# Score matmuls of an attention kernel issued by pairs of heads, with the masks head by head in turn

### Which function is being tuned?

```python
q = q * f; k = k * f                                   # rotary factor
att = jnp.einsum('bhqd,bhkd->bhqk', q, k) * (1.0 / math.sqrt(HD))
att = jnp.where(causal, att, jnp.finfo(att.dtype).min)
y = jnp.einsum('bhqk,bhkd->bhqd', softmax(att), v) @ W_proj.T + b_proj
x = layernorm(x + y)
top_vals, top_idx = jax.lax.top_k(x @ Wr + br, 2)      # expert layer
h = relu(x @ W1[e] + b1[e]); y_e = h @ W2[e] + b2[e]
x = layernorm(x + sum of gate[e] * y_e)
```

### Which lines change?

Max fills come in pairs n and n + 1, one in each half of the array. TensorE issues the exponential fill k, then the scores of both max fills, then the exponential fill k + 1, then the masks of the two fills in turn. Where a fill has two heads, the scores go head by head of the two fills in turn, and the masks of the first heads come before the scores of the second. The values come behind the first pair of a group instead of behind its third fill (groups of two fills keep their place). Both max fills of a diagonal pair are released with their last masks. The start-up fills take the same order.

```diff
--- before.py
+++ after.py
@@ -112,7 +112,6 @@
 INVERSE_STD = [(3, 11), (0, 6)]
 NORMALISE = [(0, 1), (0, 7)]
 LAG = 2
-VALUES_AFTER = 2
 
 RING_MAX = 3
 RING_EXP = 3
@@ -986,8 +985,22 @@
 
     @block.tensor
     def _(pe):
-        def fill_max(b, q, n):
+        def max_scores(b, q, n, place):
             i, piece, heads, k0, w = MAX_FILLS[n]
+            u = 4 * b + q
+            h = heads[place]
+            rows = slice(HALF * (h % 2), HALF * (h % 2) + SHIFT_ROW)
+            return pe.matmul(ring_max[n % RING_MAX][:, place * w:(place + 1) * w],
+                             q_st[rows, q, h // 2, P * i:P * (i + 1)], k_st[rows, q, h // 2, k0:k0 + w],
+                             start=True, stop=k0 + w < P * (i + 1))
+
+        def max_mask(n, place, f):
+            i, piece, heads, k0, w = MAX_FILLS[n]
+            rows = slice(HALF * (heads[place] % 2), HALF * (heads[place] % 2) + HALF)
+            return pe.matmul(ring_max[n % RING_MAX][:, (place + 1) * w - P:(place + 1) * w], mask_l[rows, f, :],
+                             mask_r[rows, f, :], start=False, stop=f == 1)
+
+        def max_free(b, q, n):
             u = 4 * b + q
             if n == 0:
 
@@ -997,19 +1010,35 @@
             if not (isinstance(u, int) and u == 0 and n < RING_MAX):
 
                 pe.wait_ge(max_taken, taken_before(u, n, RING_MAX))
+
+        def fill_max_pair(b, q, n):
+
+            i, piece, heads, k0, w = MAX_FILLS[n]
             diag = k0 + w == P * (i + 1)
-            for place, h in enumerate(heads):
-                out = ring_max[n % RING_MAX][:, place * w:(place + 1) * w]
-                r = HALF * (h % 2)
-                rows = slice(r, r + SHIFT_ROW)
-                last = pe.matmul(out, q_st[rows, q, h // 2, P * i:P * (i + 1)], k_st[rows, q, h // 2, k0:k0 + w],
-                                 start=True, stop=not diag)
-                if diag:
-
-                    for f in range(2):
-                        last = pe.matmul(out[:, w - P:w], mask_l[r:r + HALF, f, :], mask_r[r:r + HALF, f, :],
-                                         start=False, stop=f == 1)
-            last.then_inc(max_full, 1)
+            max_free(b, q, n)
+            for place in range(len(heads)):
+                first = max_scores(b, q, n, place)
+                if place == 0:
+                    max_free(b, q, n + 1)
+                second = max_scores(b, q, n + 1, place)
+                if diag and place < len(heads) - 1:
+                    mask_pair(n, place)
+            if not diag:
+                first.then_inc(max_full, 1)
+                second.then_inc(max_full, 1)
+            return diag
+
+        def mask_pair(n, place):
+            for f in range(2):
+                first = max_mask(n, place, f)
+                second = max_mask(n + 1, place, f)
+            return first, second
+
+        def mask_last(b, q, n):
+
+            first, second = mask_pair(n, len(MAX_FILLS[n][2]) - 1)
+            first.then_inc(max_full, 1)
+            second.then_inc(max_full, 1)
 
         def fill_exp(u, q, g, k):
             c, j, q0, w, _, heads_at = GROUPS[g]
@@ -1115,15 +1144,14 @@
 
             u = 4 * b + q
             for g in range(NG):
-                for k in range(FILLS[g]):
+                for k in range(0, FILLS[g], 2):
                     fill = max_fill_beside(b_max, q, FILL0[g] + k)
-                    if k % 2 == 0:
-                        fill_exp(u, q, g, k)
-                    if fill:
-                        fill_max(*fill)
-                    if k % 2:
-                        fill_exp(u, q, g, k)
-                    if k == min(VALUES_AFTER, FILLS[g] - 1):
+                    fill_exp(u, q, g, k)
+                    diag = fill and fill_max_pair(*fill)
+                    fill_exp(u, q, g, k + 1)
+                    if diag:
+                        mask_last(*fill)
+                    if k == 0:
                         if g >= LAG:
                             values(u, q, g - LAG)
                         elif not (isinstance(b, int) and b == 0 and q == 0):
@@ -1137,12 +1165,14 @@
         for job in START[:-1]:
             side_job(0, 0, job, START.index(job))
         pe.wait_ge(masks_in, 16 * 8)
-        for n in range(NMAX):
-            fill_max(0, 0, n)
-        for n in range(AHEAD):
-            if n == MT_AFTER + RING_MAX:
+        for n in range(0, NMAX, 2):
+            if fill_max_pair(0, 0, n):
+                mask_last(0, 0, n)
+        for n in range(0, AHEAD, 2):
+            if n == MT_AFTER + RING_MAX - 1:
                 side_job(0, 0, "mt+", START.index("mt+"))
-            fill_max(0, 1, n)
+            if fill_max_pair(0, 1, n):
+                mask_last(0, 1, n)
         for q in range(QUADS):
             unit(0, q, 0)
         with pe.Fori(1, B - 1) as b:
```

### Where does the old version spend its time?

The page is one execution under the profiler, slowest core; times in us unless marked ns, Lnnn a source line. Parts: engine busy times, 40 slices in busy tenths (PEclk is TensorE's granted clock), DMA queues, the critical chain, the costliest instruction groups (busy, mean ns, idle before and its releaser), DMA issues. The chain is left out here.

```text
span 842.4 us, 17884 instructions
## 1 busy us (share of the span) xinstructions
PE 704.7 (84%) x5614; PEld 447.7 (53%) x5614; DVE 523.8 (62%) x1310; ACT 450.0 (53%) x942; POOL 301.1 (36%) x393
## 2 busy tenths in 40 slices
PE   3399999999999998999999999999710999999900
PEld 1255545455445554554555554543410999999900
DVE  5388888788988786888888889740260122222236
ACT  3005767666556674656676657585300555555405
POOL 6001223212113643122463311272252355555556
PEclk9556999999979999899999999995855899999955
DMA  3504304414301432220452420010134977777473
GB/s 93 85 2 60 99 1 60 77 22 63 104 14 31 104 61 47 61 90 2 62 101 40 71 77 15 3 37 10 45 101 116 315 228 236 221 226 232 118 189 110
DMA packets 63717, 76.40 MB, mean 91 GB/s; under 512 B 8061, under 2 KB 50815, under 8 KB 63632
## 3 DMA queue, kind: packets, MB, share of 16 engines
q1 hardware_dynamic: 54864, 64.76, 31.8%
q0 software_dynamic: 4544, 8.47, 3.2%
q10 hardware_dynamic: 4224, 2.10, 1.0%
HBM read 43.88 MB, written 14.76 MB: 70 GB/s over the span
## 5 line engine op out<-in xcount | busy, mean ns | idle before, releaser
L649 ACT ACTIVATE pt<-ring_exp 128x512 f32<-128x512 f32 (+2 forms) x640 | 321.4, 557 | 231.6 <-PE ring_exp L1026 227.8
L734 DVE TENSOR_REDUCE neg<-ring_max 128x1 f32<-128x512 f32 (+3 forms) x640 | 369.3, 630 | 77.8 <-PE ring_max L1010 61.4
L1005 PE MATMUL ring_max<-k_st,q_st 62*128 62x512 f32 (+3 forms) x768 | 274.3, 437 | 28.7 <-issue 16.6
L1026 PE MATMUL ring_exp<-q_st,k_st 64*128 64x512 f32 (+3 forms) x768 | 250.3, 422 | 7.0 <-issue 2.9
L1005 PEld LDWEIGHTS ring_max<-k_st,q_st 62*128 62x128 f32 x768 | 136.0, 200 | 113.2 <-DVE neg L734 88.1
L1042 PE MATMUL o_bank<-pt,v_aug 128*32 128x512 f32 (+3 forms) x1536 | 173.3, 525 | 9.2 <-issue 4.2
L1026 PEld LDWEIGHTS ring_exp<-q_st,k_st 64*128 64x128 f32 x768 | 130.4, 195 | 73.2 <-ACT pt L649 47.5
L540 POOL TENSOR_SCALAR_AFFINE_SELECT pt<-pt 128x512 f32<-128x512 f32 x128 | 81.2, 636 | 212.4 <-ACT pt L649 212.2
L1010 PE MATMUL ring_max<-mask_r,mask_l 64*128 64x128 bf16 x1024 | 135.9, 235 | 0.0
L1283 POOL DMA_INDIRECT y_dram<-y_gated,dest_i x78 | 76.7, 983 | 82.6 <-DVE y_gated L1365 70.8
L1360 DVE TENSOR_TENSOR y_sum<-yp,w 128x256 f32<-128x256 f32 x39 | 16.6, 424 | 114.9 <-PE yp L1433 114.9
(11 more groups left out here) (130 smaller groups left out, 459.7 us busy)
## 6 DMA issues: line engine op xcount, KB each, us to landing
w<-in_w_all SPq DMA_DIRECT2D x39, 578.0 KB, 4.3
xin<-rows_dram SPq DMA_DIRECT2D x39, 130.0 KB, 2.7
q_st<-high SPq DMA_DIRECT2D x64, 64.0 KB
k_st<-high SPq DMA_DIRECT2D x64, 64.0 KB
q_st<-qk SPq DMA_DIRECT2D x64, 64.0 KB
k_st<-qk SPq DMA_DIRECT2D x64, 64.0 KB
rows<-x_dram SPq DMA_DIRECT2D x16, 256.0 KB, 3.3
x_t<-in_xT SPq DMA_DIRECT2D x4, 512.0 KB, 5.4
```

The costliest lines, as they stand in the source:

```text
L649: act.activation(pt[:, slot, head_slice(heads), 0:w], ring_exp[(FILL0[g] + k) % RING_EXP][:, 0:len(heads) * w] .rearrange("p (h w) -> p h ...
L734: dve.tensor_reduce(neg[:, q % 2, piece, head_slice(heads), i], ring_max[n % RING_MAX][:, 0:len(heads) * w].rearrange("p (h w) -> p h w", ...
L1005: last = pe.matmul(out, q_st[rows, q, h // 2, P * i:P * (i + 1)], k_st[rows, q, h // 2, k0:k0 + w], start=True, stop=not diag)
L1026: last = pe.matmul(ring_exp[s % RING_EXP][:, place * w:(place + 1) * w], k_st[rows, q, h // 2, P * j:P * (j + 1)], q_st[rows, q, h // 2, q ...
```

### What were the times without the change?

| | before |
|---|---|
| time, median of 3 runs | 840.91 us (832.93 to 841.43) |
| the profiled execution's own time | 844.19 us |
| its span | 842.4 us |
| TensorE matmuls busy (5614) | 704.7 us, 84% |
| TensorE weight loads busy | 447.7 us, 53% |
| VectorE busy | 523.8 us, 62% |
| ScalarE busy | 450.0 us, 53% |
| GpSimd busy | 301.1 us, 36% |

### What was predicted before the run?

It took TensorE and VectorE to hold each other through three banks. Of 25 to 61 us saved in TensorE's queue about 15 us reach the end, the values' move counts zero, giving 826 us, range 804 to 848 us.

### What happened to the run time?

Slower: a run takes 1.9% more time than it did.

The kernel after took 854.24 us (median, 853.29 to 858.09) beside 840.68 us for the kernel before: a ratio of 1.0193, 95% interval 1.0142 to 1.0244. It became slower, by 1.4 to 2.4%.

A forecast was written before the change was run, and what follows sets the result against it.

The forecast's parts named there:

- A pair of fills saves 0.1 to 0.24 us of TensorE's queue: Scores and masks of paired heads: alternating array halves saves 25 to 61 us of TensorE's queue, about 15 us reaching the end.
- Time saved in TensorE's queue shortens the kernel: Attention stretch from 282 to 318 us: TensorE busy 35.33 of 36 us, so about 15 us of savings reach the end.
- The late release of a diagonal pair's first bank: Diagonal pairs: 0.3 us in each of 192, half uncovered on VectorE, costs 29 us; slower by over 1% had chance 0.21.
- The values' earlier place: Values one pair earlier: VectorE keeps two full banks instead of three, the following bank wait gets shorter; priced at zero.

### Why was the prediction wrong?

The main cause: with three banks for the maxima, the pair order (the scores of two fills first, then the masks of both in turn) makes TensorE and VectorE wait for each other. Undoing the pair order and keeping the new place of the values brought 838.1 us beside 838.9 for the kernel before; undoing it only in the start-up, where nothing but fills for the maxima run (34.3 us before, 39.9 after), brought 848.1 us. So of the 854.2 us some 6 us are the pair order in the start-up and 10 us the pair order in the steady stage, where fills for the maxima and for the exponentials run side by side. With a fourth bank for the maxima (and two instead of three for the exponentials) the same pair order cost no more than the 2 us between 832.9 us with it and 831.0 without, and these are within the spread of the runs.

How it happens, read from one period of the start-up after the change. VectorE began two reductions at 37.38 us. When the first was done, TensorE could write the second bank of the next pair, at 38.13. Only behind these scores came the masks of both heads, so both banks were handed over for VectorE to begin at 38.99. That took 0.86 us, while VectorE had one reduction left, half of the 1.29 us that the two took, and was through with it at 37.38 + 1.29 = 38.67. It lost 0.32 us, and the next pair could not start earlier either, since its second bank hung on VectorE again. Before, each head's masks followed its own scores, and nothing that waited for a bank stood between a finished score and its release.

The Trainium skill, page "Perfetto Trace Analysis", section "Optimization Strategy", says that one gap repeating on the engine that should be saturated can mean there is too little PSUM for the next tile. The trace agrees: gaps of 0.32, 0.45 and 0.56 us between pairs with three banks, and 17 reductions in one unbroken run of 9.43 us with four.

Point by point:

- *A pair of fills saves 0.1 to 0.24 us of TensorE's queue, 25 to 61 us over 256 pairs, of which 15 reach the end.* This is the step that failed. The count was wrong too: a unit has twelve pairs with masks, 192 in all, as the prediction itself says one paragraph later, so its own prices make 19 to 46 us. The masks of two heads do overlap: the time in which any mask ran fell by 34 us (135.9 to 101.9). But TensorE's matmuls in total were busy as long as before, 464.9 and 465.6 us of the steady stage, and no gain was seen at the end: where the loss was taken away, the steady stage took the same in both orders, 467.3 us each when VectorE reduced only half of every fill, and 479.5 us without the pair order and 478.8 with it on four banks. The gain measured 0, not 15 us. The Trainium skill, page "TensorE: Matmul & The Clock Gate", section "The mechanism", says that a weight load overlaps running matmuls only where the row groups differ. The shorter mask time is in keeping with that, but the ends of matmuls are modelled and no run here shows the rule.
- *Time saved in TensorE's queue shortens the kernel, since TensorE is busy 35.33 of 36 us.* Too much was read into this. The Trainium skill, page "Perfetto Trace Analysis", section "Identifying the Most-Contended Engine", warns that the matmuls' busy share does not show how near TensorE is to its limit. The runs agree: with the same matmuls, busy 95 or 96% each time, the steady stage took 488.6 us before, 479.5 us with four banks and the values early, and 467.3 us with halved reductions. VectorE, and the banks between the two, have a part in the pace.
- *The late release of a diagonal pair's first bank, 29 us if half of 0.3 us is uncovered in each of 192 pairs, ending near 855 us.* This was named as the way to a slower time, and it was what happened. Its size was too large, about 16 us, and the end agreed with 855 by luck, because the 15 us of gain set against it were missing. The 18 diagonal pairs of the start-up lost 5.6 us, 0.31 us each, so there the 0.3 us was right and nothing covered it; the other 174 lost about 10 us, 0.06 us each. The prediction also named half of the mechanism only: the release is late not just by the partner's matmuls but by the partner's wait for a bank, which now stands ahead of the first head's masks.
- *The values' earlier place, priced at zero.* Right: moved alone, it gave a ratio of 0.9984 (0.9943 to 1.0025). The weight loads' wait for exponentials that it raised from 47.5 to 104.7 us is a wait moved, not added: their wait for a bank of the maxima fell from 88.1 to 39.6 us.
- *The start-up* had no term of its own. Its 52 fills have nothing else to run beside them, and they gave over a third of the loss. With halved reductions it still lost 4.3 us by the pair order, with a fourth bank 1.1 us: there it was the missing bank, more than VectorE's speed.

Left open: why the overlapped masks shorten nothing even with VectorE short or with four banks; whether the pair order with three banks would cost the same with the values in their old place, which was not run; and how much of the steady loss comes from the exponential fill that the pair order puts ahead of the masks, which was not moved by itself. Against a large part of it speaks the kernel with four banks and the pair order, where weight loads wait longer for exponentials (148.2 us, 104.4 with three banks) and the loss is gone.

### What carries over to other kernels?

When two results are issued in turn in one in-order queue, everything that waits for the second's buffer also holds back the first. Count the buffers that the consumer holds at that moment: with a ring of three and pairs, it had one reduction left, about 0.65 us, against 0.86 us until the next release. And a large new wait in a profile is no loss by itself; run its cause alone before blaming it.

### What did the runs show of the hardware that was not expected?

- A change of place that was worth nothing with three banks of exponentials was worth 70 us with two (901.05 and 831.0 us), so a measured "no difference" holds only for the buffers that it was measured with. Why it is worth so much was not found.
- Sharing the banks as four and two, with the values early, was 1% faster than the kernel before with three and three, 831.0 us (0.9898, 0.9819 to 0.9978), though ScalarE's ring became the shorter one.
- The stage after the last mask differed between executions with the granted clock. From the last mask to about the last exponentials TensorE had 0.76 of full speed in before and 0.96 in after, between its levels of 1.2 and 2.4 GHz, and the stretches took 43.4 and 38.6 us. TensorE was busy 0.95 and 0.93 of the steady stage ahead of it in the two. With halved reductions the same stretch had 1.00 in the order of before and 0.91 in that of after (34.1 and 37.0 us), the other way round. So part of a single profile's difference of spans (9.1 us here) need not be the change's, and the medians (13.6 us apart) and the stages are what to compare.
